# First feed-forward layer: choice by the logistic function's argument, outputs scaled by ACT and summed by POOL

## The diff under test

The loops are unrolled. The mask goes: DVE forms, for every logit, the gap to the second largest and the distance to the mean of the two, and takes min(1e30 x gap, distance), in two halves; ACT's logistic function then gives zero for what was not chosen, and its accumulator gives the sums over the outputs, expert by expert. ACT copies each expert output out of its bank multiplied by the share, into `TS`; POOL adds the eight in three steps; DVE adds the sum to `X`. The biases of the experts come from one product of shares and biases, for which the shares are turned; DVE adds it to `X`. Outputs have three banks instead of four, and PE forms the outputs of tile p - 2 beside the logits of tile p. The functions of the row statistics are those of the layer before. The diff, cut to its core (the network of maxima, the loads and the tiles' addresses are nearly as they were):

```diff
                 def _(pool):
-                    def body(i, u):
-                        if not last(i, 2):
-                            norm_pool(pool, S, i + 2)
...
-                        pool.tensor_tensor(EX[u], L[u], bc(half, E0), ALU.subtract).then_inc(S["sub"], 1)
...
-                        pool.tensor_tensor(EX[u], EX[u], MS, ALU.mult).then_inc(S["me"], 1)
...
+                    root_pool(pool, S, 0)
+                    root_pool(pool, S, 1)
+                    for k in range(TILES):
+                        if k + 2 < TILES:
+                            root_pool(pool, S, k + 2)
+                        pool.wait_ge(S["sc"], 4 * k + 4)
+                        t = TS[k % 2]
+                        pool.tensor_tensor(t[:, 0:4, :], t[:, 0:4, :], t[:, 4:8, :], ALU.add).then_inc(S["pl"], 1)
+                        pool.wait_ge(S["pl"], 2 * k + 1)
+                        pool.tensor_tensor(t[:, 0:2, :], t[:, 0:2, :], t[:, 2:4, :], ALU.add).then_inc(S["pl"], 1)
+                        pool.wait_ge(S["pl"], 2 * k + 2)
+                        pool.tensor_tensor(t[:, 0, :], t[:, 0, :], t[:, 1, :], ALU.add).then_inc(S["sum"], 1)
...
                 def _(pe):
+                    def rows(k):
+                        pe.wait_ge(S["xn"], k + 1)
+                        if k >= 3:
+                            pe.wait_ge(S["xp"], k - 2)
...
+                    def outputs(k, q):
+                        n = 4 * k + q
+                        if n >= 3:
+                            pe.wait_ge(S["sc"], n - 2)
...
+                    rows(0)
+                    for p in range(TILES + 2):
+                        j = p - 2
                         for q in range(4):
+                            if p < TILES:
+                                logits(p, q)
+                            if j >= 0:
+                                outputs(j, q)
+                            if q == 0 and j >= 0:
+                                shares(j)
+                            if q == 1 and j >= 0:
+                                biases(j)
+                            if q == 3 and p + 1 < TILES:
+                                rows(p + 1)
...
                 def _(act):
+                    def scaled(k, q):
...
+                        for e in (2 * q, 2 * q + 1):
+                            t = act.activation(TS[k % 2][:, e, :], ps[:, 4 + n % 3, (e % 2) * D:(e % 2 + 1) * D], ACT.Copy, scale=ce[k % 3][:, e:e + 1])
+                        t.then_inc(S["sc"], 1)
...
+                            t = act.activation(GAP[:, e, :], GAP[:, e, :], ACT.Sigmoid, scale=2.0, accum_out=ce[k % 3][:, e:e + 1])
...
+                    for p in range(TILES + 2):
+                        j = p - 2
+                        for q in range(4):
+                            if p < TILES:
+                                keep(p, q)
+                            if j >= 0:
+                                scaled(j, q)
...
+                        if p + 1 < TILES:
+                            columns(p + 1)
+                        if 1 <= p <= TILES:
+                            chosen(p - 1)
...
                 def _(dve):
...
-                        dve.tensor_reduce(ce, EX[u], AX.X, ALU.add).then_inc(S["ce"], E0)
...
-                            fin(dve.scalar_tensor_tensor(row(X, i), ps[:, 4 + e // 2, (e % 2) * D:(e % 2) * D + D], ce[:, e:e + 1], row(X, i), ALU.mult, ALU.add))
...
+                        dve.tensor_tensor(GAP, l, bc(low1, E0), ALU.subtract).then_inc(S["gap"], 1)
...
+                        dve.tensor_tensor(MID, l, bc(half, E0), ALU.subtract).then_inc(S["mid"], 1)
...
+                            dve.scalar_tensor_tensor(GAP[:, r, :], GAP[:, r, :], 1.0e30, MID[:, r, :], ALU.mult, ALU.min).then_inc(S["low"], 1)
...
+                    for k in range(TILES + 3):
+                        if k >= 3:
+                            added(k - 3)
+                        if k < TILES:
+                            two_largest(k)
+                        if k + 2 < TILES:
+                            stats_dve(dve, S, k + 2, 1.0)
+                        if k < TILES:
+                            choose(k)
+                        if k + 2 < TILES:
+                            normal_dve(dve, S, k + 2)
+                        if 1 <= k <= TILES:
+                            biased(k - 1)
```

More of the change, by code:

```diff
@@ L611, in build @@
         rw, ew = A.take(KC * N0), A.take(KC * N0)
-        b16 = A.take(2 * N0 // P).rearrange("p (m n) -> p m n", m=2)
-        parts = A.take(3 * N0 // P).bitcast(BF16).rearrange("p (k m n) -> p k m n", k=3, m=2)
-        b3 = A.take(N0, 3).bitcast(BF16)
+        b16 = A.take(N0 // P)
+        parts = A.take(3 * N0 // P // 2).bitcast(BF16).rearrange("p (k n) -> p k n", k=3)
+        b3 = A.take(N0 // 2, 3).bitcast(BF16)
         ones3 = A.take(P // 2, 3).bitcast(BF16)
+        be = A.take(D, E0)
         AFTER_F0 = A.at
         def load_f0(sp):
-            for m, n in enumerate(("b0r", "b0e")):
-                sp.dma_start(b16[:, m, :], ins[n].rearrange("a (p n) -> (a p) n", p=P)).then_inc(G["b"], 16)
-            for n, t in (("w0r", rw), ("w0e", ew)):
+            sp.dma_start(b16, ins["b0r"].rearrange("a (p n) -> (a p) n", p=P)).then_inc(G["b"], 16)
+            for n, t in (("w0r", rw), ("w0e", ew), ("b0e", be)):
                 sp.dma_start(t, ins[n]).then_inc(G["w"], 16)
@@ L624, in load_f0 @@
             for k in range(3):
-                for m in range(2):
-                    sp.dma_start(b3[k:k + 1, m * N0:(m + 1) * N0].rearrange("a (p n) -> a p n", p=P),
-                                 parts[:, k, m, :]).then_inc(G["b3"], 16)
+                sp.dma_start(b3[k:k + 1, :].rearrange("a (p n) -> a p n", p=P), parts[:, k, :]).then_inc(G["b3"], 16)
         def split_bias(pool):
@@ L632, in split_bias @@
             pool.memset(ones3, 1.0).then_inc(G["one3"], 1)
-            pool.wait_ge(G["b"], 32)
+            pool.wait_ge(G["b"], 16)
             for k in range(3):
-                st(pool.tensor_copy(parts[:, k, :, :], b16))
-                st(pool.tensor_tensor(b16, b16, parts[:, k, :, :], ALU.subtract))
+                st(pool.tensor_copy(parts[:, k, :], b16))
+                st(pool.tensor_tensor(b16, b16, parts[:, k, :], ALU.subtract))
             pool.wait_ge(G["one3"], 1)
@@ L775, in layer0_ffn @@
         def layer0_ffn():
-            S = sems("f0", "bn seen mv var rstd xn xT xnT lg lgs net mid sub exps me mask fin ce eo xo pl")
+            S = sems("f0", "bn mv var rstd xn xT xnT lg lgs net gap mid low cs eo sc c8 c8s bo pl sum xp xo")
             A = Arena(AFTER_F0)
@@ L780, in experts @@
                 return A.take(n * D).rearrange("p (e o) -> p e o", e=n)
-            xTs = [xnT[:, :, :], A.take(KC * P).rearrange("p (c s) -> p c s", c=KC)]
             L = [b[:, :, :].rearrange("p h t -> p (h t)").rearrange("p (e o) -> p e o", e=E0) for b in (prb, prT)]
             A0 = Arena()
-            EX = [A0.take(N0).rearrange("p (e o) -> p e o", e=E0) for _ in range(2)]
-            MS = A0.take(N0).rearrange("p (e o) -> p e o", e=E0)
+            GAP = A0.take(N0).rearrange("p (e o) -> p e o", e=E0)
+            MID = A0.take(N0).rearrange("p (e o) -> p e o", e=E0)
+            XT4 = A0.take(4 * D).rearrange("p (u c s) -> p u c s", u=4, c=KC)
+            TS = [A0.take(N0).rearrange("p (e o) -> p e o", e=E0), prb2[:, :, :].rearrange("p h t -> p (h t)").rearrange("p (e o) -> p e o", e=E0)]
             assert A0.at <= AFTER_A0
@@ L789, in layer0_ffn @@
             hi2, mid2, lo2, low2 = experts(2), experts(2), experts(2), experts(2)
-            hi1, mid1, lo1, low1, sm, half = (experts(1)[:, 0, :] for _ in range(6))
-            ce = A.take(E0)
+            hi1, mid1, lo1, low1, both, half = (experts(1)[:, 0, :] for _ in range(6))
+            ce = [A.take(E0) for _ in range(3)]
+            c8 = A.take(P, E0)
             def bc(ap, n):
                 return ap.rearrange("p (a o) -> p a o", a=1).to_broadcast([P, n, D])
[L798 to L805, removed]
             with nc.Block() as block:
@@ L809, in _ @@
                 def _(pool):
-                    def body(i, u):
-                        if not last(i, 2):
-                            norm_pool(pool, S, i + 2)
[L813 to L816, removed]
-                        pool.tensor_tensor(EX[u], L[u], bc(half, E0), ALU.subtract).then_inc(S["sub"], 1)
-                        pool.wait_ge(S["mask"], i + 1)
-                        pool.wait_ge(S["exps"], i + 1)
-                        pool.sem_inc(S["pl"], 1)
-                        pool.tensor_tensor(EX[u], EX[u], MS, ALU.mult).then_inc(S["me"], 1)
@@ L823, in _ @@
-                    norm_pool(pool, S, 0)
-                    norm_pool(pool, S, 1)
-                    steps(pool, body)
+                    root_pool(pool, S, 0)
[10 more added lines that the diff above has]
```

(163 more changed lines are left out.)

## What the kernel has to compute

```python
h = hidden_states.reshape(T, H)                                 # 2048 x 256
logits = (h @ router_w.T + router_b).reshape(T, O, E)           # O = 256 outputs, E = 8 experts
probs = softmax(logits, axis=-1)
w, sel = top_k(probs, 2)
w = w / sum(w, axis=-1, keepdims=True)
c = zeros((T, E)).at[t_idx, sel].add(w)                         # sum over the 256 outputs
expert_out = einsum('th,eoh->teo', h, expert_w) + expert_b[None, :, :]
final = einsum('te,teo->to', c, expert_out)
```

## The kernel as it stood

| | us |
|---|---|
| median of 3 runs (lowest to highest) | 2420.42 (2419.74 to 2424.28) |
| the profiled execution, and its span | 2415.86, 2414.1 |
| first and last work of the layer in the trace | 173.7, 523.0 |
| 260 to 340 us: PE, DVE, ACT, POOL busy, of 80 | 71.19, 76.29, 15.11, 40.73 |
| ACT copy of 128x256 out of a bank, mean | 0.38 |
| DVE `normalise` of 128x256 / `half` of 128x256, mean | 0.41 / 0.29 |
| DVE max, 128x1024: first (L932) / next (L933), mean | 4.97 / 1.21 |
| DVE mask (L974) / sum over outputs (L958), 128x2048, mean | 2.29 / 2.28 |
| granted PE clock, 260 to 340 us / 500 to 520 us (share of full) | 0.98 / 0.69 |

### Its profile

One profiled execution on the slowest core, in us unless ns is written; L12 is line 12 of the kernel. 1 busy time (PEld: TensorE's weight loads), 2 busy tenths in 40 slices (PEclk: granted clock), 3 DMA queues, 4 the chain that ended last, 5 costly groups with the idle time before them and its releaser, 6 DMA issues. The chain is left out here.

```text
span 2414.1 us, 32886 instructions
## 1 busy us (share of the span) xinstructions
PE 1882.3 (78%) x11340; PEld 1250.9 (52%) x11357; DVE 1327.4 (55%) x2736; ACT 728.0 (30%) x2752; POOL 764.0 (32%) x768
## 2 busy tenths in 40 slices
PE   6989989858999533334999999994299979995495
PEld 4653333337777411113888888873144446664373
DVE  5758999951555477773444455434522225554534
ACT  5752212202555211111333333331000015552240
POOL 4644554430333300000455555540000003331245
PEclk9999999976999755555999999995599988996697
DMA  5000000021000100003000000001000000002253
GB/s 202 2 1 0 0 0 0 0 85 38 1 1 1 39 0 0 0 0 122 1 1 1 1 1 1 2 1 53 0 0 0 0 21 1 1 1 117 85 142 118
DMA packets 20697, 63.10 MB, mean 26 GB/s; under 512 B 4688, under 2 KB 13072, under 8 KB 18224
## 3 DMA queue, kind: packets, MB, share of 16 engines
q1 hardware_dynamic: 16192, 49.36, 5.7%
q0 software_dynamic: 4368, 11.93, 2.0%
HBM read 50.90 MB, written 10.35 MB: 25 GB/s over the span
## 5 line engine op out<-in xcount | busy, mean ns | idle before, releaser
L559 ACT ACTIVATE prb<-ps,nmx 128x128 f32<-128x128 f32 x1024 | 361.7, 377 | 102.2 <-DVE nmx L518 101.8
L553 POOL TENSOR_TENSOR prb<-prb,rden 128x512 f32<-128x512 f32 x256 | 266.0, 1039 | 350.8 <-DVE rden L523 350.8
L1245 POOL TENSOR_TENSOR arena<-arena 96x256 f32<-96x256 f32 x256 | 180.8, 726 | 211.8 <-DVE arena L1269 211.1
L559 ACT ACTIVATION_READ_ACCUMULATOR prb<-ps,nmx 128x1 f32 x1024 | 222.3, 217 | 0.0
L527 DVE COPY prT<-ps 128x512 f32<-128x512 f32 x192 | 130.5, 680 | 123.8 <-PE ps L573 122.4
L518 DVE TENSOR_REDUCE nmx<-ps 128x4 f32<-128x512 f32 x256 | 170.9, 679 | 35.1 <-PE ps L1086 33.9
L1268 DVE TENSOR_TENSOR arena<-ps,C 96x512 f32<-96x512 f32 x128 | 87.3, 682 | 162.6 <-PE ps L1351 162.6
L846 PE MATMUL ps<-arena 128*128 128x512 f32 x256 | 132.5, 642 | 26.0 <-DVE X L964 22.1
L846 PE MATMUL ps<-arena,xnT 128*128 128x512 f32 x256 | 131.6, 638 | 14.5 <-DVE X L964 10.7
L573 PE MATMUL ps<-C,prb 128*128 128x128 f32 x768 | 123.5, 284 | 23.3 <-POOL prb L553 12.1
L1351 PE MATMUL ps<-xnT,arena 128*96 128x128 f32 x1024 | 122.8, 276 | 0.5 <-ACT xnT L1298 0.5
(11 more groups left out here) (330 smaller groups left out, 3607.3 us busy)
## 6 DMA issues: line engine op xcount, KB each, us to landing
y_rows<-prb SPq DMA_DIRECT2D x47, 128.0 KB, 1.7
arena<-in_ctx_pairs SPq DMA_DIRECT2D x4, 1024.0 KB, 7.9
arena<-in_w3gu SPq DMA_DIRECT2D x1, 4096.0 KB, 13.3
X<-in_x SPq DMA_DIRECT2D x1, 2048.0 KB, 9.9
arena<-in_w0r SPq DMA_DIRECT2D x1, 2048.0 KB, 15.5
arena<-in_w0e SPq DMA_DIRECT2D x1, 2048.0 KB, 20.2
arena<-in_w1o SPq DMA_DIRECT2D x1, 2048.0 KB, 13.8
arena<-in_w1q SPq DMA_DIRECT2D x1, 2048.0 KB, 24.4
```

Source lines behind the costliest of these rows:

```text
L553: pool.tensor_tensor(PR[k % 2][:, heads(b), :], PR[k % 2][:, heads(b), :], cols(rden[:, heads(b)], P), ALU.mult).then_inc(S["nrm"], 1)
L559: t = act.activation(PR[k % 2][:, h, :], ps[:, b, (h % 4) * P:(h % 4 + 1) * P], ACT.Exp, bias=nmx[:, h:h + 1], accum_out=sums[:, h:h + 1])
L1245: pool.tensor_tensor(qr[:, u, f, :, :], qc[:, u, f, :, :], qs[:, u, 1 - f, :, :], ALU.add).then_inc(S["qs"], 1)
```

## Forecast, written ahead of the run

It took a chain of waits from POOL's order to bound the layer: 18.3 + 6.9 + 2.1 = 27.3 us per tile against 20.96, +82 us over 13 tiles, giving 2498 us, range 2468 to 2522.

## Timing with the edit

The kernel now needs 3.6% more time.

The changed kernel takes 2505.02 us (median of 4 runs, 2497.87 to 2511.24), the kernel before 2420.08 us (4 runs, 2415.89 to 2424.28): a ratio of 1.0359, with a 95% interval of 1.0342 to 1.0375.

What follows compares the result with a forecast made beforehand.

Steps and rivals of the forecast that it cites:

- the chain of waits that it named: Before rows(p + 1), PE waits for ACT's copies, POOL's additions, POOL's root, then DVE's normalising and bias addition: 6.9 us.
- PE's own work per tile, 18.3 us: PE's products per tile, four bias products fewer: 4 x 2.23 + 4 x 1.92, turn 0.92, two new products 0.8.
- The wait, 6.9 us: PE after each tile: ACT copies 0.75, POOL's additions with hand-offs 4.0, root 0.95, DVE's normalise and bias addition 1.2.
- The slow restart, 2.1 us: PE's first products after idling run slower: 1.7 us lost in the earlier trace with the bias, estimated at 2.1.
- Thirteen tiles at 27.3 us, +82 us: Tiles p = 2 to 14 each take 27.3 us instead of 20.96, adding 82 us.
- The ends of the pipeline cost what they did, or some us less: The first two tiles and the pipeline's emptying cost about as before, some us less.
- DVE needs some 16.5 us per tile: DVE's tile of 20.96 us loses first-maximum delay 3.7, mask 2.29, sum 2.28, additions 4.3; gains about 7.7 us.
- The other side, 2393 us if the wait were mostly hidden: PE's wait mostly hidden: 19 us per tile, bound by PE and DVE with POOL's additions; kernel near 2393 us.

## Review

### Why the layer got slower, and what the forecast had right and wrong

The main cause is the order of two pieces of work on POOL. POOL does the root (the reciprocal of the rows' standard deviation) that tile p + 1 needs for its normalised rows behind the three additions of tile p - 2, and these wait for the last output that PE forms before it turns (transposes) the rows of tile p + 1. So after each tile PE waits for ACT, POOL and DVE in a row: 6.87 us, thirteen times, 89 us in all. Behind each wait comes a slow restart: PE's first four products take 3.78 us instead of 1.98, at a granted clock of 0.50 of full where it was read. With the root alone moved one tile ahead the wait was 0.75 us, a tile 19.02 us instead of 27.26, and the kernel took 2393.96 us instead of 2505.02.

The forecast was 2498 us (2468 to 2522); 2505 us were measured, and the chain of waits that it named is the one that the runs showed. Point by point:

- *PE's own work per tile, 18.3 us.* With PE kept busy through the wait by products that nobody reads, so that no restart was slow, a tile took 25.16 us; less the 6.87 us of the wait that is 18.29.
- *The wait, 6.9 us.* It was 6.87, but its terms were off by up to 0.4 us and made up for each other, so that it came out this close is luck. From PE's last output to POOL's start it took 389.52 - 388.56 = 0.96 us (put at 0.75), POOL's additions with hand-offs 393.96 - 389.52 = 4.44 (put at 4.0), the root 394.55 - 393.96 = 0.59 (put at 0.95, its mean over 32 roots of the kernel before), normalising and the bias addition 395.44 - 394.55 = 0.89 (put at 1.2).
- *The slow restart, 2.1 us.* With PE kept busy through the whole wait a tile fell from 27.30 to 25.16 us and the kernel from 2505 to 2472.61 us, so it was 2.14 us. The estimate was raised, without a stated working, from the 1.7 us that followed an idle time of 2.22 us in the trace before; that there is such a loss was read rightly, its exact size was luck.
- *Thirteen tiles at 27.3 us, +82 us.* They took 27.26 us each instead of 20.90, +82.6 us.
- *The ends of the pipeline cost what they did, or some us less.* This step failed. They took 439.5 - 354.3 = 85.2 us instead of 350.4 - 271.8 = 78.6, 6.6 us more, which is about the 7 us between the forecast and the measurement (in runs that spread over 13 us). The filling took 27.8 us instead of 30.9, but from the last turn to the end of the last addition the layer needs 57.4 us instead of 47.7. With the root one tile ahead this end took 57.6 us, so POOL's order is not its cause.
- *DVE needs some 16.5 us per tile.* The terms named for it (20.96 - 3.7 - 8.9 + 7.7) come to 16.1. From the normalised rows at 394.55 to the end of the minima at about 410.3 us it was 15.7. This does not set the pace, since DVE waits for the root.
- *The other side, 2393 us if the wait were mostly hidden.* With the root one tile ahead the kernel took 2393.96 us, at 19.02 us per tile, so that side was sized well; only the order on POOL kept the change from it.

What makes the end longer can be read in part. The last tile still passes through DVE's choice, ACT's sums, the scaled copies, POOL's additions and the final addition, one after the other. POOL's additions for the tiles before it fall into DVE's choice of the two largest logits there:

```profile
580.66 2.37 POOL L806 TENSOR_TENSOR prb<-prb 128x1024 f32<-128x1024 f32 x1 [22.32 <-ACT prb L889]
580.73 2.84 DVE L937 TENSOR_TENSOR arena<-arena 128x512 f32<-128x512 f32 x1
```

The step that took 2.84 us took 0.69 in the middle of the layer. From its first maximum to its last minimum DVE took 598.37 - 578.46 = 19.9 us, against 410.29 - 395.54 = 14.8 in a tile of the middle, where POOL was idle meanwhile. PE, with gaps in its work, runs at a granted clock of 0.67 from 600 to 620 us, but it ran at 0.69 from 500 to 520 us before the change too. How the 9.7 us divide among these was not tested.

That DVE's work fits beside POOL's additions only with mutual delay can be read in the run with the root ahead: POOL's first addition took 7.53 us there and 2.34 us where DVE idled. The Trainium skill's page "SBUF — State Buffer", section "Who interferes with whom", says that a DVE instruction with two SBUF inputs contends with a GpSimd instruction that reads SBUF, that the port pair they share is an exclusive lock, and that the order of issue decides who blocks. This case agrees, in both directions: in the kernel before, DVE's first maximum of a tile, issued while POOL was multiplying, took 4.97 us, against 1.21 for the next of its size.

```profile
367.14 4.50 POOL L821 TENSOR_TENSOR arena<-arena 128x2048 f32<-128x2048 f32 x1 [4.88 <-DVE arena L974]
...
367.76 4.97 DVE L932 TENSOR_TENSOR arena<-prT 128x1024 f32<-128x1024 f32 x1
```

### What to carry to other kernels

An engine works in its order, so a small piece that the next tile needs must not stand behind a large one whose inputs come last in this tile. When work is moved to an engine, follow what it already produces for others, and ask for each of these pieces when it is ready and what it now stands behind. A stage in which a tile takes far longer than any of its engines works for it (27.26 us against 20 here) is held by such waits. On PE an idle stretch can be paid twice, by itself and by a slow restart after it: so it was behind every wait of 6.87 us here.

### What the runs showed of the hardware that was not expected

- The length of PE's idle stretch alone did not decide how it restarted. Four products, 1.98 us at full clock, took 3.75 to 3.78 us behind every wait of 6.87 us, at a granted clock of 0.50 where it was read. Behind waits of 3.11 us (with POOL's first two additions left out) they took 1.98 us in two tiles of thirteen and 2.61 to 3.78 in the others. Behind 1.30 us (with PE kept busy for part of the wait) nine tiles of twelve were slow and three were not. With the root one tile ahead, where PE waited at most 0.76 us for the turn, they took 1.98 us behind each of the thirteen turns.
- A POOL instruction can be held up through a whole row of DVE's instructions, not just one. With the root one tile ahead, the addition that takes 2.34 us by itself took 7.53 (389.29 to 396.82), while DVE ran eight two-input instructions back to back until 394.62; the next on DVE needs the result of the last of these. That POOL got in at that wait is read from the order of the lines and was not tested. The root took 2.53 us there instead of 0.55, beside one subtraction on DVE.
